# Graph sums from rows and weights split into fp32r high and low halves, with fixed places for the groups

## The diff under test

`split_rows` holds each normalized row twice, as an fp32r high half and the fp32r rest, 512 numbers; one gather brings both. In the first sweep ScalarE rounds the high half, VectorE subtracts, and two more stores per chunk write them. The weights are split in place when the table is decoded. Per group VectorE makes one plain one-hot for four tiles and multiplies it by both halves of the weights; per tile TensorE does three fp32r passes. The ring holds three groups (12 tiles of 2 KB rows), and the row numbers pass through a table in DRAM. Every block of the 49 has at least five groups, the empty ones past them none; a group has a place of its own: after each of an expert's three layers, 24 places a chunk, six per block of which five are used, and the fifth takes what is left. The opening does the sums of five blocks, so that each step does those of blocks 1 to 3 of the next chunk and block 0 of the one after it, and sums alternate between two PSUM banks.

```diff
-RING = 16
-HALF = RING // 2
-SUB = 4
 GT = 4
+IN_RING = 3
+RING = IN_RING * GT
+SLOTS = 5
+PER_STEP = 6
+NORM_AT = (CT - 1) * PER_STEP // 3
...
-        select = sb("select", [P, GT, P])
+        select = [sb(f"select_{q}", [P, 2, GT, P], F32R) for q in "hl"]
-        ring = sb("ring", [P, RING, D])
+        ring = sb("ring", [P, RING, 2 * D], F32R)
...
+        def groups_of(eng, starts, j, s_, group):
+            if s_ < SLOTS - 1:
+                group(starts[j] + s_, 0)
+            else:
+                with eng.Fori(starts[j] + s_, starts[j + 1]) as q:
+                    group(q, 1)
+        def places(i):
+            return [(e_, w_, j, s_) for e_ in range(EXP) for w_ in range(3) for j in range(CT) for s_ in range(SLOTS)
+                    if j * PER_STEP + s_ == e_ * 3 + w_ and not last_block((i + 1) * CT + 1 + j)]
...
             def gather_round(r, first):
...
+                for g in range(IN_RING):
+                    pool.wait_ge(idx_staged[g], (r + 1) * 16)
+                    if not first:
+                        pool.wait_ge(groups_used, r * IN_RING + (g + 1 - IN_RING + 2))
+                    pool.sem_inc(pool_go, 1)
+                    for t in range(GT):
+                        pool.indirect_dma_start(
+                            ring[:, g * GT + t, :].bitcast(F32), None, split_rows,
+                            bass.IndirectOffsetOnAxis(ap=gather_idx[:, g, t:t + 1], axis=0)).then_inc(gathered[g], 16)
...
+            def split_rows_out(i, b, it):
+                act.wait_ge(split_stored[b], 32 * (it + 1))
+                copy(xs_h[b][:, :, :], xa_n[b][:, :, :]).then_inc(split_high, 1)
+                act.wait_ge(split_low, i + 1)
+                for q, t in enumerate((xs_h[b], xs_l[b])):
+                    act.dma_start(split_rows[bass.ds(i * CW, CW), q * D:(q + 1) * D].rearrange("(t p) d -> p t d", p=P),
+                                  t[:, :, :].bitcast(F32)).then_inc(split_stored[b], 16)
...
+            def block_sum(n, starts, j, s_, buf):
...
                     for t in range(GT):
-                        mm(ps[:, 6, 0:D], select[:, t, :], ring[:, bass.ds((q % (RING // GT)) * GT + t, 1), :],
-                           start=False, stop=False).then_inc(tiles_used, 1)
+                        hot_h, hot_l = (s[:, buf[1], t, :] for s in select)
+                        at_ = (q % IN_RING) * GT + t
+                        x_h, x_l = (ring[:, bass.ds(at_, 1), q_ * D:(q_ + 1) * D] for q_ in (0, 1))
+                        mm(sums, hot_h, x_h, start=False, stop=False)
+                        mm(sums, hot_h, x_l, start=False, stop=False)
+                        ins = mm(sums, hot_l, x_h, start=False, stop=False)
+                    ins.then_inc(groups_used, 1)
...
             def c_first():
-                for k in range(CT):
-                    block_sum(0, k)
+                starts = block_starts(pe, 0, CT + 2)
+                for n in range(CT):
+                    for s_ in range(SLOTS):
+                        block_sum(n, starts, n, s_, (n % 2, (n + s_ + 1) % 2))
                 turn_x2(0)
                 router(0)
+                for s_ in range(SLOTS):
+                    block_sum(CT, starts, CT, s_, (0, (CT + s_ + 1) % 2))
...
-            step_on(V.tensor_scalar(groups_f[:, :], groups_f[:, :], 1.0, None, ALU.max))
+            step_on(V.tensor_scalar(groups_f[:, 0:TILES], groups_f[:, 0:TILES], float(SLOTS), None, ALU.max))
...
+                v.wait_ge(split_high, i + 1)
+                V.tensor_tensor(xs_l[b][:, :, :], xa_n[b][:, :, :], xs_h[b][:, :, :].bitcast(F32), ALU.subtract).then_inc(split_low, 1)
...
+                link(V.tensor_copy(recs[:, u0:u1, 0, :].bitcast(F32R), recs[:, u0:u1, 1, :]))
+                link(V.tensor_tensor(recs[:, u0:u1, 1, :].bitcast(F32R), recs[:, u0:u1, 1, :], recs[:, u0:u1, 0, :], ALU.subtract))
...
-                        V.tensor_scalar(select[:, t, :], iota[:, :], row_of[:, bass.ds(q * GT + t, 1)],
-                                        recs[:, bass.ds(q, 1), 1, t], ALU.is_equal, ALU.mult).then_inc(select_ready, 1)
+                def group(q, again):
+                    v.wait_ge(groups_used, q + (1 + again))
+                    V.tensor_tensor(hot_l, iota[:, :].unsqueeze(1).to_broadcast([P, GT, P]),
+                                    row_of[:, bass.ds(q * GT, GT)].unsqueeze(2).to_broadcast([P, GT, P]),
+                                    ALU.is_equal).then_inc(hots_made, 1)
...
+                    v.wait_ge(hots_made, q + 1)
+                    V.tensor_tensor(hot_h, hot_l.bitcast(F32), w_h, ALU.mult)
+                    V.tensor_tensor(hot_l, hot_l.bitcast(F32), w_l, ALU.mult).then_inc(select_ready, 1)
```

More of the change, by code:

```diff
@@ L55 @@
 DECODE_AT = 8
-RING = 16
-HALF = RING // 2
-SUB = 4
 GT = 4
 GROUP = GT * P
-GROUP_SHIFT = GROUP.bit_length() - 1
-MAX_GROUPS = (P * EC + FILLERS * P * TILES) // GROUP + BLOCKS + 1
-MAX_ROUNDS = -(-GT * MAX_GROUPS // RING)
+IN_RING = 3
[3 more added lines that the diff above has]
+NORM_AT = (CT - 1) * PER_STEP // 3
+MAX_GROUPS = (P * EC + FILLERS * P * TILES) // GROUP + SLOTS * TILES + 1
+MAX_ROUNDS = -(-MAX_GROUPS // IN_RING)
+THIRD = -(-(1 << 16) // IN_RING)
 TT = (MAX_ROUNDS + 1) * RING
-HEAD_T = 4 * RING
+HEAD_T = 5 * RING
+MID_T = TT // 2 // RING * RING
 TQ = TT // UNIT
@@ L175, in build @@
             qmax, qsum = mb("qmax", [P, CT * HEADS]), mb("qsum", [P, CT * HEADS])
+            with ExitStack() as first_sweep:
+                xs_h, xs_l = ([first_sweep.enter_context(nc.sbuf_tensor(f"xs_{q}{b}", [P, CT, D], F32R)) for b in (0, 1)]
+                              for q in "hl")
+                wx_s, bdkv, lower, head_mask = (first_sweep.enter_context(nc.sbuf_tensor(n, s_, F32)) for n, s_ in (
+                    ("wx_s", [P, KF, D]), ("bdkv", [P, 2, P]), ("lower", [P, P]), ("head_mask", [P, P])))
             qx = mb("qx", [P, CT, D])
@@ L232, in build @@
         head_loaded, table_loaded, idx_ready = sem("head_loaded"), sem("table_loaded"), sem("idx_ready")
-        idx_staged = [sem(f"idx_staged{h_}") for h_ in (0, 1)]
-        gathered = [sem(f"gathered{q}") for q in range(RING // SUB)]
-        rows_ready, tiles_used, select_ready = sem("rows_ready"), sem("tiles_used"), sem("select_ready")
+        idx_stored, hots_made, select_ready = sem("idx_stored"), sem("hots_made"), sem("select_ready")
+        idx_staged = [sem(f"idx_staged{g}") for g in range(IN_RING)]
+        gathered = [sem(f"gathered{g}") for g in range(IN_RING)]
+        rows_ready, groups_used = sem("rows_ready"), sem("groups_used")
+        split_high, split_low = sem("split_high"), sem("split_low")
         params, diag_zero, mix_done, ew_loaded, bn_ready = (
@@ L247, in build @@
         axn_stored = [sem(f"axn_stored{b}") for b in (0, 1)]
+        split_stored = [sem(f"split_stored{b}") for b in (0, 1)]
         xm_stored = [sem(f"xm_stored{b}") for b in (0, 1)]
@@ L265, in build @@
         out_stored = [sem(f"out_stored{b}") for b in (0, 1)]
+        idx_parts = ((x1[0], 0, HEAD_T), (x1[1], HEAD_T, MID_T), (cx, MID_T, TT))
+        assert max(z - a for _, a, z in idx_parts) <= CT * D
         A_LOOPED = (CHUNKS - 3) // 2
@@ L285, in ahead, with ahead_blocks, block_starts, last_block @@
             last(FULL, 0, FULL // 2)
+        def ahead_blocks(eng, first, step, last):
+            first()
+            with eng.Fori(0, FULL // 2 - 1) as it:
+                for b in (0, 1):
+                    step(it * 2 + b, b, it)
+            for i in (FULL - 2, FULL - 1):
+                step(i, i % 2, i // 2)
+            last(FULL, 0, FULL // 2)
+        def block_starts(eng, n0, n):
+            return [eng.value_load(group_i[0:1, bass.ds(n0 + q, 1)], min_val=0, max_val=MAX_GROUPS) for q in range(n)]
+        def groups_of(eng, starts, j, s_, group):
[4 more added lines that the diff above has]
+                    group(q, 1)
+        def last_block(n):
+            return isinstance(n, int) and n >= TILES
+        def places(i):
+            return [(e_, w_, j, s_) for e_ in range(EXP) for w_ in range(3) for j in range(CT) for s_ in range(SLOTS)
+                    if j * PER_STEP + s_ == e_ * 3 + w_ and not last_block((i + 1) * CT + 1 + j)]
         block = ctx.enter_context(nc.Block())
@@ L342, in _ @@
             for b in (0, 1):
-                pool.wait_ge(axn_stored[b], 16 * (FULL // 2 + 2 - b))
+                pool.wait_ge(split_stored[b], 32 * (FULL // 2 + 2 - b))
             rounds = pool.value_load(rounds_i[0:1, 0:1], min_val=2, max_val=MAX_ROUNDS)
             def gather_round(r, first):
[L347 to L358, removed]
+                for g in range(IN_RING):
[7 more added lines that the diff above has]
+                            bass.IndirectOffsetOnAxis(ap=gather_idx[:, g, t:t + 1], axis=0)).then_inc(gathered[g], 16)
             gather_round(0, True)
@@ L404, in _ @@
```

(135 more changed lines are left out.)

53 lines of the change are left out of this document (29 added, 24 removed).

## What the kernel has to compute

```python
xn = layernorm(x)
gnn = segment_sum(edge_weight[:, None] * xn[dst], src, 6250)   # rows gathered by dst, summed into src
x = x + gnn + mix(xn)           # linear attention of 8 heads and an MLP of 1024 with gelu
f = layernorm(x)
w = softmax(f @ Wr + br)        # 8 experts, all of them computed for every row
h = relu(bn1(f @ W1[e] + b1[e]))
h = relu(bn2(h @ W2[e] + b2[e]))
x = x + sum_e w[:, e] * (h @ Wo[e] + bo[e])
```

## Where the time went without the edit

| What | Value |
|---|---|
| Time of the profiled execution, and its span | 2671.39 us, 2669.6 us |
| Busy share of the span: PE, PEld, DVE, ACT, POOL | 81%, 61%, 51%, 39%, 51% |
| Stretch 1500 to 1700 us: PE, DVE, ACT, POOL busy | 180.82, 99.27, 75.27, 121.99 us of 200 |
| Granted TensorE clock in that stretch | 0.95 |
| First block sum of the last stage starts | 985.77 us |
| Transposes of two neighbouring chunks' normalized rows, in the chain that ended last | 1215.00 and 1348.03 us |
| One `select` (VectorE, 128x128), one subtraction of halves (VectorE, 128x512) | 350 ns, 692 ns (the latter from 1200 to 2600 us) |

### Its profile

One profiled execution on the slowest core, in us unless ns is written; L12 is line 12 of the kernel. 1 busy time (PEld: TensorE's weight loads), 2 busy tenths in 40 slices (PEclk: granted clock), 3 DMA queues, 4 the chain that ended last, 5 costly groups with the idle time before them and its releaser, 6 DMA issues.

```text
span 2669.6 us, 36569 instructions
## 1 busy us (share of the span) xinstructions
PE 2170.8 (81%) x10173; PEld 1630.7 (61%) x10174; DVE 1369.6 (51%) x3272; ACT 1042.4 (39%) x1622; POOL 1369.9 (51%) x1340
## 2 busy tenths in 40 slices
PE   0002886999999985799889989899899989898998
PEld 0001554566666654577777767777777767776787
DVE  9997773222333224445454545454555545554555
ACT  5433562323334240333343333333334333343456
POOL 4994777700002017565656565656565656565620
PEclk9999997999999997799999999999999999999999
DMA  3001331212214113333333333333333333333340
GB/s 100 0 0 41 121 112 61 59 50 79 89 52 126 43 45 104 87 82 93 84 92 83 94 87 89 87 95 87 90 90 95 85 86 87 91 89 88 89 54 10
DMA packets 137224, 206.71 MB, mean 77 GB/s; under 512 B 47004, under 2 KB 100624, under 8 KB 136976
## 3 DMA queue, kind: packets, MB, share of 16 engines
q0 software_dynamic: 55072, 131.06, 18.3%
q10 hardware_dynamic: 57228, 66.83, 7.7%
q1 hardware_dynamic: 24804, 7.30, 1.2%
HBM read 175.57 MB, written 29.00 MB: 77 GB/s over the span
## 4 chain that ended last, share of the span: by engine, by line
PE 68%; DVE 12%; DMA 7%; issue 5%; ACT 5%; POOL 2%; DVEq 1%; ACTq 0%; SPq 0%; POOLq 0%
PE ps L884 16%; PE ps L913 7%; PE ps L840 7%; PE ps L832 6%; PE ps L914 6%; PE ps L915 6%; DMA ring<-xn_rows,gather_idx 6%; PE ps L939 3%; PE ps L940 3%; PE ps L941 3%; PE ps L814 2%; DVE wts L1125 2%; DVE wts L1126 2%; POOL ring L355 2%; PE ps L815 1%
## 5 line engine op out<-in xcount | busy, mean ns | idle before, releaser
L355 POOL DMA_INDIRECT ring<-xn_rows,gather_idx x992 | 977.0, 985 | 1055.4 <-PE ps L884 460.9
L884 PE MATMUL ps<-ring,select 128*128 x1976 | 535.8, 428 | 160.6 <-SPq L414 144.6
L659 ACT ACTIVATE whole<-ps,bn_t,bn_s 128x512 f32<-128x512 f32 (+1 forms) x416 | 320.3, 770 | 746.5 <-PE ps L915 477.3
L884 PEld LDWEIGHTS ps<-ring,select 128*128 128x128 f32 x1976 | 388.5, 209 | 285.3 <-issue 221.9
L1354 DVE TENSOR_TENSOR h_l<-whole,h_h 128x512 fp32r<-128x512 f32 (+1 forms) x416 | 275.8, 672 | 259.2 <-ACT h_h L660 257.8
L1311 DVE TENSOR_SCALAR select<-iota,row_of,recs 128x128 f32<-128x128 f32 x988 | 296.1, 350 | 219.0 <-PE ps L884 187.0
L660 ACT ACTIVATE h_h<-ps,bn_t,bn_s 128x512 fp32r<-128x512 f32 (+1 forms) x416 | 317.6, 763 | 0.0
L338 POOL DMA_INDIRECT edge_table<-units,adr x233 | 226.6, 972 | 103.2 <-issue 77.3
L939 PE MATMUL ps<-ew_h,h_h 128*128 128x256 f32 x784 | 221.5, 283 | 4.7 <-DVE x L1347 4.7
L940 PE MATMUL ps<-ew_l,h_h 128*128 128x256 f32 x784 | 219.1, 279 | 0.0
L941 PE MATMUL ps<-ew_h,h_l 128*128 128x256 f32 x784 | 218.6, 279 | 0.0
(11 more groups left out here) (217 smaller groups left out, 3067.8 us busy)
## 6 DMA issues: line engine op xcount, KB each, us to landing
ring<-xn_rows,gather_idx POOLq DMA_INDIRECT x992, 2.8
xa<-in_x ACTq DMA_DIRECT2D x26, 512.0 KB, 3.6
xn_rows<-xa_n ACTq DMA_DIRECT2D x13, 512.0 KB, 3.0
xmid<-xmT ACTq DMA_DIRECT2D x13, 512.0 KB, 2.7
xmT<-xmid ACTq DMA_DIRECT2D x13, 512.0 KB, 6.1
xa_n<-xn_rows ACTq DMA_DIRECT2D x13, 512.0 KB, 5.8
cx<-xm_rows ACTq DMA_DIRECT2D x13, 512.0 KB, 4.8
xm_rows<-xa ACTq DMA_DIRECT2D x12, 512.0 KB, 3.4
```

The costliest lines, as they stand in the source:

```text
L355: pool.indirect_dma_start(ring[:, j, :], None, xn_rows, bass.IndirectOffsetOnAxis(ap=gather_idx[:, half, j % HALF:j % HALF + 1], axis=0),) ...
L659: nc.scalar.activation(whole[:, half, 0:w], src_, func, **k)
L884: mm(ps[:, 6, 0:D], select[:, t, :], ring[:, bass.ds((q % (RING // GT)) * GT + t, 1), :], start=False, stop=False).then_inc(tiles_used, 1)
```

## Forecast, written ahead of the run

The matmul engine was taken to set the last stage's pace. Eleven steps save 264 us and the twelfth 20; the opening gives back 10 and first sweep 15: 2671 - 284 + 25 = 2412 us, range 2345 to 2515.

## Measured

The edit cost 2.6% of the run time.

The changed kernel takes 2741.34 us (median of four runs, 2740.56 to 2742.18); the kernel before took 2672.2 us beside it (median of four). The ratio is 1.026, with a 95% interval of 1.0242 to 1.0278: slower by 69 us, where 260 us less was forecast.

What follows compares the result with a forecast made beforehand.

Steps and rivals of the forecast that it cites:

- The steps over the chunks: Last stage: each of eleven steps with blocks falls from 133 to 109 us, 264 us off in all.
- some places will wait: Last stage: VectorE's 14 us a step more, on 67, stays below the matmuls; some places wait, step 109 us against 106.
- The waits and most of the slow clock behind them should go: Block sums: five groups a block over 24 places let gathers land, removing waits like 3.38 us a sum and most slow clock.
- the four sums of a step: Last stage: four block sums take 55 us a step before and 28 us after, at 7 us per 20 tiles.
- let gathers land in time: Last stage: groups spread over 24 places give gathers time; 80 issues of 1.25 us make 100 us a step.
- The splitting of the rows: First sweep: two splitting operations a chunk give back about 15 us.
- The opening: Before the first expert layer: now five blocks bound by gathers, it gives back about 10 us.
- The three passes a tile: Block sums: three fp32r passes of 128x256 take 0.35 us a tile, 28 us a step.
- the cost of one-hots: VectorE: three 128x512 operations a group at 692 ns, 2.1 us, against four of 350 ns.
- the gathers' issue: GpSimd: issue cost does not depend on row size (972 ns at 32 bytes, 985 ns at 1 KB), kept for 2 KB.
- the one way to end slower that was named: Gather issue grows with row bytes: at 2.2 us each, 984 gathers end near 3150 us; slower overall had chance 0.04.
- the one step without blocks: Last stage, twelfth step, with no blocks left: about 20 us off.

## Afterwards

### Why the prediction was wrong

**The main cause.** The steps over the chunks, one for each, were to fall from 133 to 109 us and carry nearly all of the gain; they stayed at 131 us. The matmuls of a block sum had stopped waiting for gathered rows and waited instead for the one-hots, which VectorE makes in its own order behind an expert's subtractions and adds: 78.3 us in the stretch from 1400 to 2200 us, where the waits for rows had been 68.5 us. With those one-hots made one place earlier, and not a single operation less, the wait fell to 5.2 us, the step to 122.4 us, and the kernel took 2646.8 instead of 2741.3 us. (The same edit shortened the wait in each block's fifth place. With that wait, the register loads and the loops taken out and the one-hots left where they were, 84.5 us of waiting for them remained.) The Trainium skill, in PSUM — Partial Sum Buffer, section Engine vs sequencer instructions, calls the queues of ScalarE, VectorE and GpSimd strict FIFO. The trace agrees with it: in the chain of waits a one-hot begins where the add ahead of it ends (1617.43 us).

**The step that failed.** The prediction granted that "some places will wait" for VectorE and allowed 3 us a step for it (109 against 106). It compared VectorE's total with TensorE's total, and VectorE did stay below, at 495.60 busy us of 800. What counted was the moment in an expert's cycle at which VectorE comes to the one-hots: for a place behind a second layer, after ScalarE's last evacuation and two subtractions, and then 2.1 us for three operations. The wait cost 12.9 us a step instead of 3. With the two products left out, so that VectorE's part shrank to one operation a group, the kernel took 2604.0 us. These waits are 10 of the 22 us by which the step missed 109 us, and the gap at the step's head is 3 more; the other 9 were not separated, and the slow clock is in them.

**The slow clock stayed.** "The waits and most of the slow clock behind them should go": the granted clock fell from 0.96 to 0.93 instead. Behind a wait of 1.72 us a tile's three passes took 0.64 us, at 1.2 GHz, instead of 0.35. With the one-hots one place earlier the clock was at 0.95, and the same matmuls were busy for 109.6 us a step instead of 114.5. Of the 27 us by which the four sums of a step were to shrink, only 10 were arithmetic: 13 tiles of float32 had taken 6.23 us, 0.48 us each, against 0.35, over 80 tiles. The other 17 were waits and slow clock, and both came back with the new waits.

**The second limit, behind the first.** The forecast let gathers land in time because 80 issues of 1.25 us make 100 us, less than a step. An average again: the ring of three groups lets GpSimd run only three groups ahead, and it idles while no sums run. As long as the one-hots were late this did not show. With them on time, the matmuls waited 45.9 us of 800 for rows, and the chain that ended last, which in the changed kernel has no gathers in it from the first expert layer on, had 245 us of their issue, 234 us of their flight and 91 us of fetching row numbers for them. With a ring of six groups, of rows of half the size, the wait was gone, the step was 114.2 us and the kernel took 2522.2 us; whether the ring or the smaller rows did it was not separated. So with the known waits away the step comes to 5 us above the forecast. Of what is left, 25.4 us of 800 is the gap at the head of the step, and GpSimd issues or steps from one gather to the next in 769.6 us of 800: the 100 us that the forecast gave it are about 109 there. Taking the register loads, the loops in the fifth places (which take whatever groups a block has left) and the longer wait in them out of the changed kernel alone gave 2669.8 us and a step of 125.5 us; they were not in the forecast at all.

**The first sweep.** The splitting of the rows there was put at 15 us. With the rounding and the subtraction left out and the stores kept, the last stage began at 993.7 us instead of 1037.7, and the kernel took 2697.6 us: 44 us. The two operations stand on the chain from one chunk's normalization to the next, the rounding with 0.96 us of it at 295.65 us, and ScalarE waits for the second before its stores and before the next chunk's exponentials.

**The opening.** The sums ahead of the first expert layer, now of five blocks instead of four, were to cost 10 us and cost 38.7. A fifth block means 20 more gathers, 25 us at 1.25 us each. And the ring stops the gathers while the first chunk's norm and routing run: GpSimd stood still for 14.72 us. With the ring of six, half rows and earlier one-hots together the opening took 117.7 us instead of 145.9; earlier one-hots alone left it at 145.3 and half rows alone at 142.4, so most of this is likely the ring.

**What held.** The three passes a tile (0.35 us), the cost of one-hots (686 ns an operation, 2.1 us a group), and the gathers' issue: 1040 ns for 2 KB rows and 1041 ns for 1 KB rows in otherwise the same kernel. So the one way to end slower that was named, an issue that grows with the bytes, did not happen; halving the rows changed next to nothing (2738.0 us).

So the kernel is slower by 69 us because what it pays outright, 52.5 us before the last stage (44 of them the splitting) and 39 us in the opening, stands against steps that gained nothing and 15 us in the one step without blocks.

### What to carry to other kernels

When work of one engine is spread into places between another engine's layers, compare the order in both queues place by place: what stands ahead of each piece in its own queue, and when that ends. A total that fits says nothing about it. When a wait is designed away, look for the next buffer or queue that ran in its shadow, and subtract only the arithmetic from the old stretch until the new waits are known.

### What the runs showed that was not expected

Five register reads, the fifth places' loops and the longer wait in them cost 5.8 us a step together (131.3 to 125.5 us without them); the longest gap ahead of the step's first transposes went from 6.2 to 1.9 us. About 3 us of the 5.8 are that gap, and about 3 the same matmuls at a clock of 0.95 instead of 0.93 (busy for 111.3 us a step instead of 114.5).

The clock does not follow from the number of waits for one-hots: 73 of them went with 0.93, but 79, just as short and 84.5 instead of 78.3 us in all, with 0.95 once the register reads were gone. Before the change 25 waits of 4.5 us at most went with 0.96. What sets it between these was not tried.
